# Local attention layers: order of GpSimd's adds, powers and multiplies for the query and key vectors

## The diff under test

GpSimd adds the halves of both sides first, in place in `straight`; one power then inverts all sixteen norms, and the two multiplies into `unit` come last. VectorE sums the squares of both sides and clips all sixteen norms in one instruction, after the queries' sums. The waits of VectorE that guard `straight`, `crossed` and `norm2` change with it.

```diff
--- before.py
+++ after.py
@@ -1060,28 +1060,21 @@
             pool.affine_select(out=before_mask[:], in_=before_mask[:], compare_op=ALU.is_ge, fill=NEG, base=0,
                                pattern=[[1, P]], channel_multiplier=-1).then_inc(const_made, 1)
 
-            def norm_inverse(l, i, j, s):
-                n = 2 * (WINDOWS * l + 2 * i + j) + 1 - s
-                pool.wait_ge(norm_ready, n + 1)
-                pool.tensor_tensor(side(rnorm, s), side(norm2, s), side(minus_half, s), ALU.pow).then_inc(r_ready, 1)
-
-            def unit_vectors(l, i, j, s):
-
-                n = 2 * (WINDOWS * l + 2 * i + j) + 1 - s
-                pool.wait_ge(crossed_ready, n + 1)
-                if not is_first(i, j):
-                    pool.wait_ge(k_turned if s else q_turned, WINDOWS * l + 2 * i + j)
-                pool.tensor_tensor(side(unit, s), straight[:, s], crossed[:, s], ALU.add).then_inc(added, 1)
-                pool.wait_ge(r_ready, n + 1)
-                pool.wait_ge(added, n + 1)
-                pool.tensor_tensor(side(unit, s), side(unit, s), side(rnorm, s).unsqueeze(2).broadcast_to([P, HL, DL]),
-                                   ALU.mult).then_inc(u_ready, 1)
-
             def window(l, i, j):
-                norm_inverse(l, i, j, 1)
-                unit_vectors(l, i, j, 1)
-                norm_inverse(l, i, j, 0)
-                unit_vectors(l, i, j, 0)
+
+                t = WINDOWS * l + 2 * i + j
+                for s in (1, 0):
+                    pool.wait_ge(crossed_ready, 2 * t + 2 - s)
+                    pool.tensor_tensor(straight[:, s], straight[:, s], crossed[:, s], ALU.add).then_inc(added, 1)
+                pool.wait_ge(norm_ready, t + 1)
+                pool.tensor_tensor(rnorm, norm2, minus_half[:], ALU.pow).then_inc(r_ready, 1)
+                pool.wait_ge(added, 2 * t + 2)
+                pool.wait_ge(r_ready, t + 1)
+                for s in (1, 0):
+                    if not is_first(i, j):
+                        pool.wait_ge(k_turned if s else q_turned, t)
+                    pool.tensor_tensor(side(unit, s), straight[:, s], side(rnorm, s).unsqueeze(2).broadcast_to([P, HL, DL]),
+                                       ALU.mult).then_inc(u_ready, 1)
 
             def inverse_deviation(l, i, j):
                 t = CHUNKS * l + 2 * i + j
@@ -1579,13 +1572,14 @@
 
             def norms(l, i, j, s):
 
-                n = 2 * (WINDOWS * l + 2 * i + j) + 1 - s
-                dve.wait_ge(sq_ready, n + 1)
+                t = WINDOWS * l + 2 * i + j
+                dve.wait_ge(sq_ready, 2 * t + 2 - s)
                 if not is_first(i, j):
-                    dve.wait_ge(r_ready, n - 1)
+                    dve.wait_ge(r_ready, t)
                 dve.tensor_reduce(side(norm2, s), side(square, s), AX.X, ALU.add).then_inc(norm_sum, 1)
-                dve.wait_ge(norm_sum, n + 1)
-                dve.tensor_scalar(side(norm2, s), side(norm2, s), 1e-24, None, ALU.max).then_inc(norm_ready, 1)
+                if s == 0:
+                    dve.wait_ge(norm_sum, 2 * t + 2)
+                    dve.tensor_scalar(norm2, norm2, 1e-24, None, ALU.max).then_inc(norm_ready, 1)
 
             def rotate(l, i, j, s):
 
@@ -1594,7 +1588,7 @@
                 qk = ps_side[s][:].rearrange("p (h d) -> p h d", h=HL)
                 dve.wait_ge(sq_ready, n + 1)
                 if not is_first(i, j):
-                    dve.wait_ge(added, n - 1)
+                    dve.wait_ge(u_ready, n - 1)
                 half = DL // 2
                 cos = rotary[:, w, s, 0, :].unsqueeze(1).broadcast_to([P, HL, DL])
                 dve.tensor_tensor(straight[:, s], qk, cos, ALU.mult)
```

## What the kernel has to compute

```python
def l2norm(t):
    return t / jnp.clip(jnp.linalg.norm(t, axis=-1, keepdims=True), 1e-12)
...
q = l2norm(q) * qs
k = l2norm(k) * ksc
q, k = rotary_xpos(q, k)          # q*cos*scale + rotate_half(q)*sin*scale; k likewise with 1/scale
o = local_attention(q, k, v)      # windows of 128 tokens, each sees itself and the one before
```

## Baseline

| what | before |
|---|---|
| median of 3 runs | 2083.54 us (2082.41 to 2091.32) |
| profiled execution's own time, its span | 2084.32 us, 2082.6 us |
| busy: TensorE, VectorE, ScalarE, GpSimd | 89%, 71%, 58%, 43% |
| window stages, first and last score product | 650.1 to 1777.9 us, with an MLP stage between |
| power, 128x8 (x128), mean | 1.647 us |
| power, 128x4 in the MLP (x16), mean | 1.016 us |
| add, 128x512 (x128), mean | 1.281 us |
| multiply, 128x512 (x128), mean | 1.107 us |
| clip on VectorE, 128x8 (x128), least, median, most | 0.171, 0.428, 1.039 us |
| GpSimd's idle time before the power | 378.8 us, behind the clip |

### Its profile

How to read it: one execution, slowest core, us unless ns; L and a number is a source line. 1 busy time by engine, 2 the same in 40 slices (tenths; PEclk the granted TensorE clock), 3 DMA queues, 4 the chain that set the end, 5 groups by cost and what they waited for, 6 DMA issues and landing times. The chain is left out here.

```text
span 2082.6 us, 44863 instructions
## 1 busy us (share of the span) xinstructions
PE 1849.6 (89%) x14144; PEld 1352.4 (65%) x14144; DVE 1485.2 (71%) x4558; ACT 1199.6 (58%) x2749; POOL 885.3 (43%) x926
## 2 busy tenths in 40 slices
PE   6659999999957999999977999599999999699976
PEld 5544444444425777777766888477777777488875
DVE  5356899999927888888864444488888888444423
ACT  3214788888864777777763333277777777433321
POOL 1001333333324566555634444355566555244433
PEclk9775999999988999999998999799999999899998
DMA  4742223323212101111003220201101110122128
GB/s 163 239 179 60 52 64 73 73 73 73 59 61 66 29 27 32 32 30 30 24 22 121 61 61 31 78 27 31 30 27 32 32 31 22 56 61 61 51 81 262
DMA packets 129388, 136.32 MB, mean 65 GB/s; under 512 B 13844, under 2 KB 112936, under 8 KB 129080
## 3 DMA queue, kind: packets, MB, share of 16 engines
q1 hardware_dynamic: 129208, 134.11, 21.8%
HBM read 87.32 MB, written 46.68 MB: 64 GB/s over the span
## 5 line engine op out<-in xcount | busy, mean ns | idle before, releaser
L1066 POOL TENSOR_TENSOR plain<-plain,l_minus_half 128x8 f32<-128x8 f32 x128 | 210.8, 1647 | 378.8 <-DVE plain L1588 378.8
L815 ACT ACTIVATE prob<-ps_t 128x512 f32<-128x512 f32 x576 | 313.2, 598 | 82.3 <-PE ps_t L739 77.5
L1459 ACT ACTIVATE plain<-plain 128x256 f32<-128x256 f32 x512 | 255.4, 500 | 84.1 <-DVE plain L1617 84.1
L876 DVE CUSTOM_DVE_ANT_0 ps_s<-ps_s,causal 128x512 f32<-128x512 f32 (+3 forms) x512 | 235.2, 521 | 18.6 <-PE ps_s L700 12.3
L597 POOL TENSOR_SCALAR_AFFINE_SELECT prob<-prob 128x256 f32<-128x256 f32 x256 | 99.5, 407 | 312.2 <-ACT prob L815 312.0
L405 PE MATMUL l_ps_k<-wqkv_s,rounded 128*128 128x512 f32 x768 | 215.4, 416 | 14.1 <-DVE rounded L1577 11.2
L765 PE MATMUL ps_o<-prob,vs 128*32 128x256 f32 (+1 forms) x2816 | 195.1, 368 | 7.1 <-ACT sums L822 4.9
L882 DVE TENSOR_REDUCE minus_far<-ps_s 128x1 f32<-128x512 f32 x256 | 164.4, 685 | 32.6 <-PE ps_s L700 29.7
L405 PEld LDWEIGHTS l_ps_k<-wqkv_s,rounded 128*128 128x128 f32 x768 | 137.2, 192 | 71.9 <-DVE rounded L1577 30.1
L739 PE MATMUL ps_t<-qs,ks 50*128 50x512 f32 (+3 forms) x768 | 151.4, 433 | 18.8 <-ACT max_parts L831 16.9
L1627 DVE TENSOR_SCALAR plain<-plain 128x256 f32<-128x256 f32 x512 | 161.2, 357 | 9.1
(11 more groups left out here) (145 smaller groups left out, 3701.1 us busy)
## 6 DMA issues: line engine op xcount, KB each, us to landing
q_parts<-shared SPq DMA_DIRECT2D x32, 256.0 KB
k_parts<-shared SPq DMA_DIRECT2D x32, 256.0 KB
qs<-q_parts SPq DMA_DIRECT2D x64, 128.0 KB, 2.8
ks<-k_parts SPq DMA_DIRECT2D x64, 128.0 KB, 3.0
plain<-layer_in SPq DMA_DIRECT2D x128, 64.0 KB, 1.9
plain<-layer_in SPq DMA_DIRECT2D x64, 128.0 KB, 2.2
layer_mid<-plain SPq DMA_DIRECT2D x64, 128.0 KB, 1.7
plain<-layer_mid SPq DMA_DIRECT2D x32, 256.0 KB, 4.9
```

What stands on the lines that cost most here:

```text
L815: act.activation(buffer_of(j, n)[:, h], ps_t[:, bank_of("tile", n, h)], ACT.Exp).then_inc(p_ready, 1)
L876: ins = dve.tensor_tensor_reduce(made, made, causal[:, CHUNK - n:CHUNK], -1.0, -NEG, ALU.add, ALU.min, minus_max[half][:, h, t:t + 1])
L1066: pool.tensor_tensor(side(rnorm, s), side(norm2, s), side(minus_half, s), ALU.pow).then_inc(r_ready, 1)
L1459: ins = act.activation(prob[p][:, h2, :], prob[p][:, h2, :], ACT.Exp, bias=minus_max[:, h:h + 1], scale=-1.0, accum_out=row_sum[:, h:h + 1])
```

## Timing with the edit

Slower: a run takes 1.8% more time than it did.

| | before | after |
|---|---|---|
| median | 2082.97 us (4 runs) | 2113.98 us (4 runs) |
| ratio, 95% interval | | 1.0178 (1.0126 to 1.023) |
| profiled execution, span | 2084.32, 2082.6 us | 2106.77, 2105.0 us |
| window stages, first to last turn of the keys and queries on TensorE, layer 0 + layer 1 | 424.9 + 423.9 us | 441.3 + 441.3 us |
| a window's period, steady part | 13.66 us | 14.16 us |

Executions of one kernel differ with the clock that TensorE was granted over the execution. Of the kernel before, 26 more were timed beside the experiments; they run from 2065.3 us at 0.955 of full speed to 2119.7 us at 0.926. A straight line through them falls by 1.7 us for each 0.001 of clock, and none lies over 5.1 us from it.

The account below looks back on a forecast made before the run. TensorE, nearly always busy in the window stage, was taken as the bound, with VectorE's held scalings delaying it: 60 x 0.75 = 45 us, less some 3 for existing collisions and a few for missed phases, giving 2120 us, range 2079 to 2138.

Parts of the forecast that it names:

- GpSimd's saved work is worth nothing: Window stage: GpSimd is off the path, ending at 710.28 before TensorE turns its vectors at 715.87, so the saving gains nothing.
- a power over 16 takes about 2.9 us: GpSimd's merged power in each window: about 2.9 us by the slope from 1.02 (4 elements) to 1.65 (8).
- When the multiplies fall: GpSimd's window after the change: multiplies at 707.6 to 708.6 and 708.6 to 709.6, the last meeting VectorE's scalings at 708.76.
- the phase repeats in each window: Window stage: TensorE and VectorE both move by the scalings' wait of 0.7 to 0.8 us, so the next window collides too.
- the size of the hold: VectorE's scalings at 708.76 wait 0.7 to 0.8 us for GpSimd's last multiply; 0.75 us a window in the sum.
- The count of about 60 windows: Window stages: about 60 of the 64 windows have the overlap of last multiply and scalings, giving 60 x 0.75 = 45 us.
- some 3 us come off for the collisions there already: Window stages: some 3 us are subtracted from the 45 us for the few collisions the kernel before already had.
- The way to no loss: GpSimd's power or the gap behind it shifts the multiplies half a microsecond past the scalings: 2083 us; within 0.5% given 0.25.

## Review

### Why the prediction was right in direction and range, and what it mis-sized

The kernel became slower because GpSimd's last multiply, over 128x512 in SBUF, moved onto the first pair of probability scalings of the step that runs beside it, and VectorE stood still for it. From the first scaling's start to VectorE's next operation it took 0.60 us in nearly every window before and 1.12 in nearly every window after; the window's period went from 13.66 to 14.16 us, and the window stages of the two layers from 848.8 to 882.6 us together. The medians are 2082.97 and 2113.98 us, and at equal granted clock the difference is an estimated 29 us (by a line through 26 executions of the kernel before, time over clock). With one wait that keeps this multiply behind the scalings, and all else of the change in place, the stages took 852.0 us, and the time was within 1 us of the kernel before at equal clock.

- That GpSimd's saved work is worth nothing: right. Its busy time fell by 28.9 us and the kernel got slower. In the opposite direction, making GpSimd idle 0.91 us in the middle of each window gave back 30.6 of the 33.8 us.
- That a power over 16 takes about 2.9 us, by the slope from 4 to 8 elements: right, 2.914.
- When the multiplies fall: right within 0.1 us. The last one was put 0.16 us ahead of the scalings and its end 0.84 behind their start; it began about 0.25 ahead of them and ended 0.79 behind their start.
- That the phase repeats in each window, since VectorE and TensorE both move by the held time: right. All 28 windows between 660 and 1060 us show 1.10 to 1.12 us, and 26 of 27 in the same stretch of the second layer. In four kernels with different holds the period grew by the held time (0.05, 0.52, 0.81 and 1.34 us held, 0.04, 0.50, 0.80 and 1.33 longer).
- The step that failed is the size of the hold. The prediction put it at 0.75 us a window, nearly all of the 0.84 us that its timetable left of the multiply when the scalings start, and it had before it one collision in the trace of before, where the pair took 1.40 us in place of 0.60. But VectorE's next operation starts 0.33 us behind the multiply's recorded end, and without a multiply it starts 0.60 us behind the pair's own start; so the hold is what is left of the multiply, less 0.27 us. In that one collision 1.07 us were left (the multiply began 0.02 us behind the first scaling, not ahead of it as the prediction read it) and 0.80 were held. After the change 0.79 were left and 0.52 were held. The count of about 60 windows was right (the trace after has 60 held pairs), so the term of the sum should have been 60 x 0.52 = 31 us in place of 60 x 0.75 = 45.
- That some 3 us come off for the collisions there already: nearly right. The kernel before has one in the steady part of each layer, and each made a step of 13.66 us last 14.76: 1.1 us each, where the prediction read 0.84 from one of them, and 2.2 us in all. With the measured hold the sum is 29 us, which is also the difference at equal clock; the medians differ by 31. So 2120 us was too high by 6 us against the median of 2114.
- The way to no loss, multiplies half a microsecond later, is real but was not what the change did: with the queries' multiply kept behind the scalings by a wait the period was 13.70 us. A multiply moved too far meets the next pair: in the kernel before, with the same multiply just ahead of the second pair of scalings, the time was 2135.5 us.

The Trainium skill, SBUF — State Buffer, section "Who interferes with whom", says that GpSimd and a `tensor_scalar` of VectorE in a two-port mode take one shared pair of ports by turns, the first for its whole instruction. The rows agree in kind: the scalings took 0.8 us more when a multiply had begun 0.03 us ahead of them, and the reciprocal of 128x2 and the maxima read from PSUM kept their times (0.17 and 0.42 us). The length agrees less well: a held scaling ended 0.15 us behind the multiply's recorded end, though it takes 0.35 by itself, so 0.2 us of it lie beside the multiply. Either that part of a scaling is not held, or the hold ends ahead of the recorded end; no run here tells which. The Trainium skill, Perfetto Trace Analysis, section "GPSIMD Engine Instruction", warns that GpSimd's spans in a profile are unreliable, and that bears on these 0.2 us.

What stays open: why the first and the last step of each layer differ from kernel to kernel by up to some 2 us each with the same holds, which is part of the 33.8 us, and what is behind those 0.2 us.

### What to carry to other kernels

Where GpSimd has time to spare, ask not how long it works but what VectorE does while it works: list VectorE's SBUF-to-SBUF `tensor_scalar` instructions on the path, and see which of GpSimd's instructions lie on them. To size a collision, take what is left of the GpSimd instruction when the VectorE one starts and correct it by a collision that the trace already has. A chain of GpSimd work that starts earlier, is shorter or is merged shifts everything behind it, and a shift of 0.6 us was worth 1.5% here; a semaphore that pinned the GpSimd instruction behind the VectorE one held the phase, and the middle steps of the window stages were within 0.6 us of the kernel before (794.5 against 793.9). The sign of such a collision stands in the profile beforehand: the same instruction with a second, longer duration in a few windows.

### What the runs showed of the hardware

- Which VectorE work GpSimd holds up: while a multiply or add of 128x512 ran on GpSimd, `tensor_scalar` over 128x256 and over 128x8 or 128x16 waited (the clip of 128x8 took 1.02 us under an add in the kernel before and 0.17 where nothing ran). A reciprocal of 128x2 took 0.17 us either way.
- How long the hold is: with a multiply on GpSimd the held pair of scalings was followed by VectorE's next operation 0.33 us behind the multiply's recorded end, whether 0.25, 0.79, 1.01 or 1.07 us of it were left; by themselves a pair takes 0.53 to 0.60. The clip of 128x16 ended 0.04 us behind the recorded end of an add though it takes 0.17 by itself.
- The other way round: in the kernel before the queries' multiply began 0.07 us behind the start of the second scaling and took 1.18 us, against 1.04 where it met none.
- GpSimd's power costs by the element: 1.016 us for 128x4, 1.647 for 128x8, 2.914 for 128x16, so about 0.16 us for each further element of a partition, and merging two powers of 8 into one of 16 saved 0.38 us.
- VectorE got in between two GpSimd instructions back to back with one of its own: with a multiply and an add behind each other, the first scaling ended 0.15 us behind the multiply's end, and the second was held by the add, so the pair took 1.89 us.
